# A fixed order of 400 work items on five engines, written anew: an attention and mixture-of-experts layer on eight cores

## The chip, the cores and the metric

One Trainium2 chip, all 8 of its cores. The time of a run is the device time of the slowest core in microseconds (us). The kernel before was timed three times; the profile is of one further execution and shows its slowest core, core 7, unless a row names another.

## The reference, cut to what matters

```
x = L0_attn_summaries                         # (2, 1024, 128) float32
x = x + attn(_layernorm(x))                   # one head, causal, top 8 scores of a row alone, softmax over these
x = x + ffn(_layernorm(x))
# ffn: _rms, 16 heads of 8, q and k each normalised by head, causal softmax attention,
#      projection (columns 0 to 31 set to 0), _rms, 4 experts (gelu, silu and two deeper ones),
#      the best 2 of 4 by token weighted and summed (columns 0 to 31 set to 0)
```

## The kernel before

A batch of 1024 tokens belongs to four cores. Each core works the first attention for all 1024 tokens in 8 tiles of 128, since everyone's keys are needed later, and the second attention and the experts for its own 256 tokens alone, in 2 tiles. The 16 heads of the second attention stand as 8 pairs, and its keys are taken in bf16 parts so that the products stay exact enough.

Each piece of work is an item, a kind and a number. The kinds that this text needs are:

- `idle` (TensorE, L1116): 30, 8, 5 and 5 matmuls on a tile of zeros that nobody reads.
- `fold.0`, `fold.1` (TensorE, L1128 to L1133, taken by ScalarE at L695 to L699): products of weights.
- `ln`, `agg`, `xn`, `xT`, `takeX` (L813, L818, L488, L1064, L703): the first layer norm, its transpose and the copy out of PSUM. `root` (GpSimd, L580, L582) makes the inverse square root.
- `q`, `scores`, `top`, `choose`, `exp`, `select`, `turn`, `av`, `x1` (L1138, L1154, L824, L830, L722, L838, L1162, L1169, L849): the first attention by tile. `x1` is the new residual; one DMA of SyncE for each tile (L569) then copies the core's own 32 rows to `xo`.
- `z`, `zc`, `zT`, `kq`, `v`, `rms`, `kn`, `r1`, `lo`, `more`, `keyT`, `qT` (L857 to L1200; `v` is L1191, `keyT` L1200, `qT` L1071): keys, queries and values of the second attention, in four groups of 256 tokens.
- `m` (TensorE, 22 items, L1223 and L1225) and `mr` (VectorE, 22 items, L902): the scores once, and the largest of each row by a reduction. `most` (GpSimd) writes it beside the queries, `qT2` (L1071) turns them again.
- `s2` (TensorE, 30 items, L1239, with a mask at L1244), `e2` (ScalarE, exponential, L780), `v2` (TensorE, 30 items, L1254): scores the other way round, and their product with the values. Four times `sums`, `back`, `inverse`, `heads` (L924, L1064, L928, L935) bring the result back.
- `y.0`, `y.1`, `y.2` (VectorE, L909, L914, L918): statistics of the core's own rows and their normalisation. `y.0` waits for the landing of all 8 DMAs of L569.
- `x2`, `xfT`, `gate`, `hb`, `act`, `down`, `out` and others (L944 to L1055, L1287, L1297, L803): the end of the attention and the experts.

What sets the order is one string, `SCHEDULE`. Every engine's program is made by a loop over all items of it in which the engine keeps its own; so the string sets the order on each engine, while how items of two engines stand to each other in it has no effect. Items are started strictly in that order on their engine, each after waits on semaphores for its inputs. `item@b` names the PSUM bank (of 8) to which TensorE writes, and from it follows one more wait: for the reader of what was in the bank last (`BEFORE` and `bank_free`). SyncE's order (input DMAs first, then the 8 copies of own rows, then the output) is written out apart from the string. Consecutive TensorE items can differ in how the array is divided: `m`, `qT` and `qT2` use it as 64 x 64, `s2` as 64 x 128, `v2` as 128 x 32, all others whole. In this text a change between these is a change of form.

```
for what, n in ORDER:
    if (what, n) in BEFORE:
        bank_free((what, n))
...
                elif what == "y":

                    if n == 0:
                        dve.wait_ge(own_ready, 16 * NT)
```

Of the kernel before, what the change touches and what calls it, by code (L numbers as in the profile page):

```python
# [162 lines left out]


SCHEDULE = """
idle.0@7 lower.0 root.0 ln.0 ln.1 agg.0 ln.2 ln.3 agg.1 xn.0 root.1 fold.0@2 idle.1@0 idle.2@1 idle.3@3 xn.1 xT.0@4 xn.2 takefold.0 fold.1@6 takeX.0
q.0@4 takefold.1 ln.4 ln.5 takeq.0 xn.3 xT.1@6 ln.6 ln.7 takeX.1 scores.0@2 agg.2 scores.1@0 root.2 top.0 q.1@1 choose.0 top.1 vo.0@3 takeq.1 choose.1
negm.0 negm.1 xn.4 scores.2@4 xn.5 takevo.0 xn.6 xT.2@5 exp.0 xn.7 top.2 exp.1 scores.3@3 takeX.2 select.0 negm.2 select.1 choose.2 turn.0@6 turn.1@0
bias.0 takeT.0 q.2@1 top.3 takeT.1 exp.2 choose.3 av.0@5 takeq.2 av.1@2 rden.0 negm.3 select.2 scores.4@6 rden.1 bias.1 x1.0 exp.3 x1.1 stats.0
scores.5@0 stats.1 top.4 pads.0 pads.1 select.3 scores.6@2 z.0 negm.4 choose.4 zroot.0 exp.4 top.5 values.0 turn.2@5 takeT.2 zc.0 turn.3@6 nqk.0  # L170
negm.5 takeT.3 choose.5 av.2@7 exp.5 scores.7@5 top.6 select.4 negm.6 select.5 av.3@0 choose.6 exp.6 vo.1@1 rden.2 rden.3 x1.2 x1.3 zT.0@7 top.7
takevo.1 turn.4@2 takez.0 turn.5@0 takeT.4 stats.2 negm.7 stats.3 pads.2 v.0@7 select.6 takeT.5 pads.3 kq.0@3 takeV.0 z.1 av.4@2 choose.7 zroot.1
takekq.0 exp.7 turn.6@3 zc.1 rden.4 rms.0 zT.1@1 av.5@0 takez.1 rms.1 x1.4 takeT.6 select.7 kq.1@2 seed.0 rden.5 stats.4 x1.5 turn.7@3 rms.2 takekq.1
stats.5 rms.3 z.2 rms.4 av.6@0 zroot.2 kn.0 takeT.7 rms.5 hi.0 zc.2 rms.6 av.7@7 r1.0 seed.1 rden.6 mid.0 rms.7 rms.8 moreh.0 rms.9 x1.6 kn.1 stats.6
zT.2@1 takez.2 rden.7 v.1@6 lo.0 takeV.1 kq.2@2 x1.7 hi.1 more.0 takekq.2 r1.1 keyT.0@3 moreh.1 mid.1 stats.7 keyT.1@2 rms.10 takeK.0 lo.1 v.2@1
rms.11 qT.0@4 z.3 takeV.2 more.1 zroot.3 seed.2 takeQ.0 qT.1@6 takeK.1 keyT.2@5 rms.12 kn.2 rms.13 keyT.3@3 rms.14 takeK.2 zc.3 m.0@0 takeQ.1 takeK.3
zT.3@4 mr.0 hi.2 m.1@5 takez.3 r1.2 m.2@0 moreh.2 mr.1 kq.3@7 mid.2 v.3@2 takekq.3 mr.2 lo.2 m.3@4 takeV.3 rms.15 most.0 m.4@6 more.2 most.1 rms.16
qT2.0@3 mr.3 seed.3 qT.2@2 most.2 takeQ2.0 qT2.1@1 keyT.4@0 takeQ2.1 rms.17 mr.4 takeK.4 keyT.5@1 kn.3 qT2.2@3 rms.18 takeK.5 s2.0@6 rms.19 takeQ.2
m.5@4 e2.0 takeQ2.2 s2.1@0 mr.5 m.6@2 most.3 hi.3 v2.0@7 e2.1 r1.3 s2.2@4 mr.6 mid.3 m.7@0 e2.2 v2.1 lo.3 mr.7 qT2.3@2 m.8@3 takeQ2.3 most.4 moreh.3
m.9@5 more.3 s2.3@1 mr.8 keyT.6@0 e2.3 keyT.7@2 mr.9 takeK.6 qT.3@1 takeQ.3 takeK.7 s2.4@4 v2.2 most.5 v2.3 y.0 e2.4 m.10@0 sums.0 y.1 s2.5@6 mr.10  # L180
e2.5 m.11@4 qT2.4@2 back.0@3 mr.11 takeQ2.4 m.12@0 e2.6 m.13@6 mr.12 s2.6@4 v2.4@2 v2.5 mr.13 e2.7 s2.7@0 m.14@4 v2.6 inverse.0 mr.14 m.15@0 most.6
qT2.5@7 mr.15 v2.7 takeQ2.5 m.16@4 e2.8 heads.0 s2.8@6 mr.16 m.17@0 mr.17 s2.9@4 e2.9 m.18@6 sums.1 m.19@0 mr.18 most.7 qT2.6@2 m.20@3 takeQ2.6 mr.19
s2.10@5 e2.10 back.1@2 v2.8@7 mr.20 s2.11@0 e2.11 v2.9 v2.10 inverse.1 heads.1 s2.12@5 e2.12 s2.13@0 m.21@3 v2.11 mr.21 e2.13 s2.14@5 v2.12 e2.14
s2.15@0 e2.15 s2.16@2 s2.17@5 root.3 v2.13 e2.16 v2.14 v2.15 e2.17 s2.18@3 s2.19@1 v2.16@0 e2.18 aoT.0@6 qT2.7@5 e2.19 s2.20@3 takeQ2.7 v2.17 e2.20
v2.18 y.2 s2.21@1 takeA.0 s2.22@3 sums.2 e2.21 root.4 s2.23@5 v2.19 x2.0 e2.22 v2.20 proj.0@7 e2.23 s2.24@1 s2.25@3 x2.1 e2.24 v2.21 v2.22 v2.23 e2.25
s2.26@6 s2.27@1 x2.2 e2.26 v2.24 sums.3 v2.25 e2.27 s2.28@3 s2.29@5 e2.28 xfT.0@7 v2.26 v2.27 e2.29 v2.28 takeF.0 v2.29 act.0 back.2@2 hb.0@5 hb.1@3
inverse.2 back.3@6 heads.2 hb.2@1 inverse.3 gate.0@2 act.1 heads.3 hb.3@0 act.2 logits.0 logits.1 base.0 aoT.1@6 hb.4@2 logits.2 takeA.1 logits.3
act.3 hb.5@4 logits.4 act.4 silu.0 win.0 hb.6@5 win.1 act.5 proj.1@3 act.6 hb.7@2 win.2 x2.3 hb.8@4 win.3 act.7 x2.4 hb.9@0 silu.1 act.8 root.5
gtanh.0 hb.10@1 act.9 hb.11@7 x2.5 act.10 hb.12@3 weights.0 act.11 hb.13@5 glu.0 act.12 xfT.1@1 hb.14@6 glu.1 takeF.1 down.0@0 weights.1 act.13
weights.2 act.14 hb.15@1 weights.3 win.4 gate.1@2 weights.4 act.15 hb.16@4 logits.5 weights.5 down.1@6 logits.6 act.16 weights.6 weights.7 hb.17@7  # L190
logits.7 weights.8 hb.18@1 logits.8 hb.19@2 logits.9 out.0 gtanh.1 act.17 hb.20@5 win.5 act.18 win.6 act.19 down.2@3 win.7 weights.9 act.20 weights.10
hb.21@4 weights.11 silu.2 hb.22@7 act.21 out.1 down.3@0 act.22 win.8 out.2 hb.23@5 weights.12 silu.3 hb.24@6 out.3 act.23 weights.13 win.9 hb.25@1
weights.14 act.24 hb.26@0 weights.15 act.25 base.1 hb.27@5 weights.16 act.26 hb.28@3 weights.17 act.27 hb.29@7 glu.2 act.28 down.4@0 glu.3 act.29
out.4 down.5@5 down.6@4 out.5 down.7@0 out.6 out.7
"""


# [1180 lines left out]
```

## Time and profile before

| what | value |
|---|---|
| three runs | 102.49, 102.62, 103.86 us; median 102.62 |
| the profiled execution, whole time | 102.22 us |
| its span, core 7, first to last instruction | 100.4 us |
| spans of the eight cores | 100.0 to 100.4 us |
| TensorE, VectorE, ScalarE, GpSimd busy | 93.8, 80.4, 68.2, 32.9 us |
| chain that ended last, by engine | VectorE 44%, TensorE 40%, issue 7%, DMA 4% |

The span leaves out 1.8 us of the profiled execution that lie before the first and behind the last instruction. Times of instructions below are counted from the span's start. A busy TensorE is not at its peak: its instructions overlap, and how far apart they start tells more than how long each lasts.

### The profile page before, as it was taken

What the parts mean: (1) busy time and instruction counts of PE and PEld (TensorE: products, weight loads), DVE (VectorE), ACT (ScalarE), POOL (GpSimd) and SP (SyncE); (2) the same over time, 40 slices, a digit from 0 to 9 for tenths busy, and PEclk for the clock granted to TensorE, in tenths of its full rate; (3) what the DMA queues carried; (4) which work ended last, traced back from release to release, by engine and by line L of the source; (5) the groups of instructions that cost most, each with busy time, mean ns of one, the idle gap of its engine ahead of it and who ended that gap; (6) DMA issues with size and microseconds to landing.
All of it is one profiled execution on the core that took longest, in us unless ns stands there. A gap on an engine that the chain in (4) does not pass through costs nothing.

```text
span 100.4 us, 3273 instructions; the slowest of 8 cores (100.0 to 100.4 us)
## 1 busy us (share of the span) xinstructions
PE 93.8 (93%) x1266; PEld 71.4 (71%) x1266; DVE 80.4 (80%) x256; ACT 68.2 (68%) x150; POOL 32.9 (33%) x98
## 2 busy tenths in 40 slices
...
DMA packets 2384, 4.19 MB, mean 42 GB/s; under 512 B 320, under 2 KB 1856, under 8 KB 2368
## 3 DMA queue, kind: packets, MB, share of 16 engines
...
q10 hardware_dynamic: 432, 0.34, 1.6%
q8 instruction: 10, 0.16, 0.6%
...
## 4 chain that ended last, share of the span: by engine, by line
DVE 44%; PE 40%; issue 7%; DMA 4%; ACT 1%; DVEq 0%; SPq 0%
DVE mx L902 17%; PE ps L1287 9%; PE ps L1254 8%; PE ps L1239 5%; DVE repl L830 4%; DMA xs<-in_x 4%; PE ps L1223 4%; PE ps L1297 3%; DVE m L824 3%; DVE psel L838 3%; PE ps L1064 2%; DVE val L866 2%; PE ps L1154 2%; DVE st L853 2%; DVE xs L849 1%
## 5 line engine op out<-in xcount | busy, mean ns | idle before, releaser
L902 DVE TENSOR_REDUCE mx<-ps 128x1 f32<-128x768 f32 (+3 forms) x22 | 23.9, 1122 | 2.2 <-PE ps L1225 2.2
L780 ACT ACTIVATE pt<-ps 128x512 f32<-128x512 f32 (+3 forms) x30 | 19.3, 684 | 5.9 <-PE ps L1244 3.9
L1223 PE MATMUL ps<-kst,qst 64*64 64x512 bf16 (+1 forms) x96 | 13.5, 348 | 0.5 <-ACT kst L530 0.3
L1254 PE MATMUL ps<-pt,vg 128*32 128x128 f32 (+3 forms) x240 | 11.4, 301 | 0.0
L722 ACT ACTIVATE prob<-ps,negm 128x128 f32<-128x128 f32 (+7 forms) x8 | 5.8, 743 | 6.3 <-DVE repl L830 6.3
L1239 PEld LDWEIGHTS ps<-qst,kst 64*128 64x128 bf16 x240 | 5.4, 94 | 6.1 <-DVE mx L902 3.1
L1154 PE MATMUL ps<-xT,qT 128*128 128x512 f32 (+3 forms) x24 | 9.1, 502 | 0.3 <-ACT qT L709 0.2
L1169 PEld LDWEIGHTS ps<-vo,pselT 128*128 128x128 f32 x72 | 8.6, 191 | 1.0 <-issue 0.6
L1169 PE MATMUL ps<-vo,pselT 128*128 128x129 f32 x72 | 9.2, 277 | 0.0
L1239 PE MATMUL ps<-qst,kst 64*128 64x64 bf16 (+3 forms) x240 | 8.2, 196 | 0.8 <-DVE mx L902 0.8
L647 POOL CAST pad<-mx 128x8 bf16<-128x8 f32 x8 | 2.0, 251 | 20.1 <-DVE mx L902 20.1
L1225 PE MATMUL ps<-cst,identb 64*64 64x256 bf16 x64 | 8.5, 269 | 0.0
L530 ACT COPY kst<-ps 128x1024 bf16<-128x1024 bf16 x8 | 7.8, 1015 | 0.4 <-PE ps L1200 0.3
L1254 PEld LDWEIGHTS ps<-pt,vg 128*32 128x32 f32 x240 | 5.5, 109 | 2.4 <-issue 0.9
L803 ACT ACTIVATE hid<-ps 128x128 f32<-128x128 f32 x22 | 5.6, 277 | 2.0 <-PE ps L1287 1.7
L1223 PEld LDWEIGHTS ps<-kst,qst 64*64 64x64 bf16 x96 | 4.2, 105 | 3.2 <-ACT kst L530 0.7
L824 DVE MAX8 m<-ps 128x8 f32<-128x128 f32 (+7 forms) x8 | 6.1, 757 | 0.3 <-PE ps L1156 0.3
L1287 PE MATMUL ps<-xfT,w 128*128 128x128 f32 x36 | 6.0, 283 | 0.0
L830 DVE MATCH_REPLACE8 repl<-m,ps 128x128 f32<-128x128 f32 (+7 forms) x8 | 6.0, 748 | 0.0
L1116 PE MATMUL ps<-idle 128*128 128x128 bf16 x48 | 4.9, 287 | 1.0 <-DVE idle L808 1.0
L1154 PEld LDWEIGHTS ps<-xT,qT 128*128 128x128 f32 x24 | 3.9, 190 | 2.7 <-issue 2.3
L838 DVE SCALAR_TENSOR_TENSOR psel<-repl,prob 128x128 f32<-128x128 f32 (+7 forms) x8 | 5.8, 747 | 0.0
...
## 6 DMA issues: line engine op xcount, KB each, us to landing
...
```

Source lines behind the costliest of these rows:

```text
L780: nc.scalar.activation(pt[:, n % NPT, :, :, 0:wdt], two("s2", n, 2 * CH).rearrange("p (a n q) -> p a n q", a=2, n=4)[:, :, :, 0:wdt], ACT. ...
L824: v.max(m8[:, n, :], two("scores", n, P * (n + 1))).then_inc(topped, 1)
L830: v.match_replace(out=repl[:, n % 2, 0:wdt], in_to_replace=m8[:, n, :], in_values=two("scores", n, wdt), imm_value=MARK).then_inc(chosen, 1)
L838: v.scalar_tensor_tensor(out=psel[:, n % 2, 0:wdt], in0=repl[:, n % 2, 0:wdt], scalar=MARK, in1=prob[:, n % 2, 0:wdt], op0=ALU.is_equal, o ...
L902: v.tensor_reduce(mx[:, g, p:p + np_], two("m", n, np_ * keys).rearrange("p (n k) -> p n k", n=np_), AX_X, ALU.max, negate=True).then_inc( ...
L1154: last = mm(bank[:, 0:wdt], qT[:, n * P:(n + 1) * P], xT[:, k0:k0 + wdt], start=True, stop=not diag)
L1169: last = mm(bank_of(what, n)[:, 0:D + 1], pselT[:, n % 2, kb * P:(kb + 1) * P], vo[:, kb, :], start=(kb == 0), stop=(kb == n))
L1223: last = mm(both[rr, at:at + wdt], stack(g)[rr, p + i, :], kst[rr, p + i, k0:k0 + wdt], start=True, stop=not diag)
L1225: last = mm(both[rr, at + wdt - 2 * P:at + wdt], identb[rr, rr], mask_q[rr], start=False, stop=True)
L1239: last = mm(banks[:, a, i, 0:half], kst[rr, p, kb * P:(kb + 1) * P], ql, start=(i == 0), stop=not diag, skip_group_check=True)
L1254: last = mm(bank[32 * i:32 * i + 32, :, at:at + half], vg[:, kb, 4 * quad + i, :], pt[:, n % NPT, :, i, 0:half], start=first, stop=final)
L1287: last = mm(bank_of(what, n)[:, 0:P], wt, rr, start=(q == 0), stop=(q == nr - 1))
```

## The change

The string `SCHEDULE` is replaced. It holds the same items, each once, and each engine runs the same instructions on the same operands; their order differs on every engine but SyncE, and so do the PSUM banks. The first lines of it:

```diff
 SCHEDULE = """
-idle.0@7 lower.0 root.0 ln.0 ln.1 agg.0 ln.2 ln.3 agg.1 xn.0 root.1 fold.0@2 idle.1@0 idle.2@1 idle.3@3 xn.1 xT.0@4 xn.2 takefold.0 fold.1@6 takeX.0
...
+idle.0@0 takefold.0 lower.0 idle.1@1 ln.0 ln.1 takeX.0 agg.0 ln.2 takeq.0 ln.3 agg.1 takefold.1 xn.0 takeX.1 xn.1 xn.2 xn.3 fold.0@3 takeq.1 xT.0@0
...
 """
```

What stands in a row on an engine, at the three places of which the prediction speaks:

TensorE, start of its program, before. L1116 is `idle`, L1128 to L1133 are the two folds, L1064 a transpose of normalised tokens, L1138 the first `q`:

```order
L1116 MATMUL ps<-idle 128x128 x30
L1128 MATMUL ps<-w 128x128
L1129 MATMUL ps<-w 128x1
L1116 MATMUL ps<-idle 128x128 x18
L1064 MATMUL ps<-ident,tmp 128x128 x2
L1132 MATMUL ps<-w 128x128
L1133 MATMUL ps<-w 128x128
L1138 MATMUL ps<-xT,wqk 128x256
```

The same place, changed:

```order
L1116 MATMUL ps<-idle 128x128 x38
L1128 MATMUL ps<-w 128x128
L1129 MATMUL ps<-w 128x1
L1064 MATMUL ps<-ident,tmp 128x128 x2
L1116 MATMUL ps<-idle 128x128 x10
L1138 MATMUL ps<-xT,wqk 128x256
L1132 MATMUL ps<-w 128x128
L1133 MATMUL ps<-w 128x128
```

Ten filler matmuls moved behind the first transposes, eight ahead of the first fold, and the second fold behind the first `q`.

VectorE, up to the first row maxima (L902 is `mr`; L494 normalises the last group, L874 to L878 end `rms`, L544 takes queries), before:

```order
L874 TENSOR_TENSOR scr<-inv 128x48
L876 SCALAR_TENSOR_TENSOR scr<-scr,val 128x48
L878 SCALAR_TENSOR_TENSOR inv<-scr,inv 128x48
L494 TENSOR_SCALAR tmp<-xs,mv,zr 128x128 x2
L544 COPY qst<-ps 128x8x64
L902 TENSOR_REDUCE mx<-ps 128x4
L513 TENSOR_TENSOR kq<-kq,pad 128x384
```

And changed:

```order
L494 TENSOR_SCALAR tmp<-xs,mv,zr 128x128 x2
L874 TENSOR_TENSOR scr<-inv 128x48
L876 SCALAR_TENSOR_TENSOR scr<-scr,val 128x48
L878 SCALAR_TENSOR_TENSOR inv<-scr,inv 128x48
L909 BN_STATS so<-xo 128x6 x2
L914 BN_AGGR mo<-so 128x2 x2
L544 COPY qst<-ps 128x8x64
L902 TENSOR_REDUCE mx<-ps 128x4
```

`y.0` (L909) and `y.1` (L914) moved from behind the twelfth row maximum to ahead of the first.

TensorE around the last `m` item (L1223, L1225), where L1239 and L1244 are `s2`, L1254 is `v2` and L1064 is `back`, before:

```order
L1064 MATMUL ps<-ident,avs 128x128 x2
L1254 MATMUL ps<-pt,vg 32x256 x4
L1239 MATMUL ps<-qst,kst 128x128 x8
L1254 MATMUL ps<-pt,vg 32x256 x8
L1239 MATMUL ps<-qst,kst 128x128 x8
L1244 MATMUL ps<-cst 128x4x32 x2
L1239 MATMUL ps<-qst,kst 128x96 x8
L1244 MATMUL ps<-cst 128x4x32 x2
L1223 MATMUL ps<-kst,qst 64x512 x4
L1225 MATMUL ps<-cst,identb 64x256 x2
L1254 MATMUL ps<-pt,vg 32x256 x4
```

And changed:

```order
L1223 MATMUL ps<-kst,qst 64x512 x4
L1225 MATMUL ps<-cst,identb 64x256 x2
L1064 MATMUL ps<-ident,avs 128x128 x2
L1239 MATMUL ps<-qst,kst 128x96 x8
L1244 MATMUL ps<-cst 128x4x32 x2
L1239 MATMUL ps<-qst,kst 128x64 x8
L1244 MATMUL ps<-cst 128x4x32 x2
L1254 MATMUL ps<-pt,vg 32x256 x8
L1064 MATMUL ps<-ident,avs 128x128 x2
```

`s2.13` (the one of 96 columns) and both of the first two `back` items moved behind the last `m`, and two `s2` and two `v2` items each now stand together.

## Rows read from the trace of the kernel before

**Rows 1.** The page's first part, then the cores view: span and granted clock.
```profile
PE 93.8 (93%) x1266; PEld 71.4 (71%) x1266; DVE 80.4 (80%) x256; ACT 68.2 (68%) x150; POOL 32.9 (33%) x98
...
core 7: 100.4 us, clock 1.000
```

**Rows 2.** The windows view of core 7 by stage: busy time of each engine.
```profile
0.00:8.80 8.80, 7.55 (x63) 6.57 (x63) 3.66 (x20) 3.05 (x8) 3.61 (x21) 1.00 0.57 126
8.80:15.30 6.50, 6.39 (x38) 4.59 (x38) 6.05 (x24) 4.28 (x11) 3.95 (x9) 1.00 0.97 288
15.30:43.20 27.90, 26.31 (x229) 21.63 (x231) 27.13 (x83) 20.21 (x42) 15.24 (x42) 1.00 0.09 33
43.20:73.70 30.50, 29.17 (x511) 17.95 (x510) 28.73 (x51) 21.68 (x38) 7.67 (x22) 1.00 0.01 2
73.70:83.10 9.40, 9.40 (x282) 6.26 (x278) 3.21 (x9) 8.79 (x18) 1.89 (x5) 1.00 0.02 5
83.10:100.40 17.30, 14.99 (x155) 14.44 (x153) 11.64 (x73) 10.15 (x39) 0.55 (x1) 1.00 0.03 9
```

**Rows 3.** Timeline of the start, core 7: start us, us, engine line op.
```profile
0.98 3.38 PE L1116 MATMUL ps<-idle 128*128 128x128 bf16 x30 [0.98 <-DVE idle L808]
...
4.97 1.63 PE L1116 MATMUL ps<-idle 128*128 128x128 bf16 x18
...
6.47 0.50 PE L1064 MATMUL ps<-ident,tmp 128*128 128x128 f32 x2
...
7.00 0.37 ACT L703 COPY xT<-ps 128x256 f32<-128x256 f32 x1 [1.53 <-PE ps L1064]
...
7.43 0.70 PE L1138 MATMUL ps<-xT,wqk 128*128 128x256 f32 x2
...
8.16 0.47 ACT L709 ACTIVATE qT<-ps,bqk 128x256 f32<-128x256 f32 x1 [0.28 <-PE ps L1138]
...
8.78 0.46 PE L1154 MATMUL ps<-xT,qT 128*128 128x128 f32 x2 [0.18 <-ACT qT L709]
```

**Rows 4.** Timeline of VectorE, core 7, around the eighth `x1` and the first `mr`.
```profile
38.28 0.34 DVE L849 SCALAR_TENSOR_TENSOR xs<-ps,rden,xq 128x128 f32<-128x128 f32 x1
...
44.27 1.23 DVE L902 TENSOR_REDUCE mx<-ps 128x4 f32<-128x1024 f32 x1 [0.20 <-PE ps L1225]
```

**Rows 5.** Groups by form: L909 and L914; then the source view of L569.
```profile
L909 DVE BATCH_NORM_STATS2 so<-xo 128x6 f32<-128x128 f32 x2 | 0.5, 281 | 0.0
L914 DVE BATCH_NORM_AGGREGATE mo<-so 128x2 f32<-128x6 f32 x2 | 0.2, 161 | 0.0
...
DMA to landing us min/median/max: 1.7/1.8/2.6
```

**Rows 6.** Timeline of TensorE, core 7: starts inside a form and across forms.
```profile
47.09 0.61 PE L1191 MATMUL ps<-w,zTs 128*128 128x128 f32 x4
47.63 0.30 PE L1223 MATMUL ps<-kst,qst 64*64 64x256 bf16 x2
...
62.30 0.27 PE L1225 MATMUL ps<-cst,identb 64*64 64x256 bf16 x2
62.41 0.59 PE L1223 MATMUL ps<-kst,qst 64*64 64x512 bf16 x4
62.84 0.27 PE L1225 MATMUL ps<-cst,identb 64*64 64x256 bf16 x2
63.05 0.29 PE L1239 MATMUL ps<-qst,kst 64*128 64x64 bf16 x8
...
70.83 0.44 PE L1064 MATMUL ps<-ident,avs 128*128 128x128 f32 x2
71.20 0.64 PE L1254 MATMUL ps<-pt,vg 128*32 128x256 f32 x8
...
73.39 0.33 PE L1239 MATMUL ps<-qst,kst 64*128 64x96 bf16 x8
...
73.71 0.62 PE L1223 MATMUL ps<-kst,qst 64*64 64x512 bf16 x4
```

More of the change, by code:

```diff
@@ L170 @@
[L170 to L193, printed above, removed]
@@ L194 @@
-out.4 down.5@5 down.6@4 out.5 down.7@0 out.6 out.7
+idle.0@0 takefold.0 lower.0 idle.1@1 ln.0 ln.1 takeX.0 agg.0 ln.2 takeq.0 ln.3 agg.1 takefold.1 xn.0 takeX.1 xn.1 xn.2 xn.3 fold.0@3 takeq.1 xT.0@0
+exp.0 idle.2@3 idle.3@3 exp.1 root.0 root.1 values.0 root.2 q.0@6 negm.0 negm.1 pads.0 ln.4 ln.5 ln.6 ln.7 negm.2 takevo.0 takeX.2 fold.1@5 agg.2
+top.0 takeT.0 exp.2 takeT.1 takeq.2 xT.1@3 choose.0 scores.0@6 scores.1@0 q.1@4 vo.0@1 exp.3 top.1 takeT.2 exp.4 scores.2@5 choose.1 xn.4 xn.5 xn.6
+xn.7 bias.0 xT.2@7 takeT.3 takevo.1 scores.3@3 exp.5 select.0 takeT.4 top.2 turn.0@4 turn.1@1 select.1 choose.2 top.3 choose.3 rden.0 q.2@6 select.2
```

28 lines of the change are left out of this document (25 added, 3 removed).

## The prediction

> **What bounds the kernel now.** I read the page's busy times first, then the windows view cut at stage borders, then the timeline at the three places where the change moves something, and last the waits. TensorE is busy for 93.8 of 100.4 us, VectorE for 80.4 [rows 1]. The page alone would make TensorE the bound; the windows tell more [rows 2]. Up to 8.8 us the kernel waits for its inputs. From 8.8 to 43.2 us VectorE is busy for 6.05 + 27.13 = 33.2 of 34.4 us, so it leaves 1.2 us idle, and TensorE 1.7: both are nearly full, and VectorE is the tighter. From 43.2 to 73.7 us, the stretch of the row maxima, VectorE has 28.73 of 30.50 and TensorE 29.17: 1.8 and 1.3 us idle. From 73.7 to 83.1 us TensorE has no idle time at all, and behind it come the experts, a short chain with little freedom. So the end is: TensorE's fixed work, plus what its changes of form cost, plus its idle time, and the idle time between 8.8 and 83.1 us is only 0.11 + 1.59 + 1.33 + 0 = 3.0 us [rows 2]. No order whatever can win more than these 3.0 us plus the forms there, and it loses wherever it opens a new hole. I do the sum as this ledger of TensorE.
>
> **The work.** It is the same instructions on the same operands; other PSUM banks cost nothing by themselves. Zero, and I see no reason for another sign.
>
> **The start (0 to 8.8 us).** `xT.0` starts at 6.47 us behind a chain of input, statistics and GpSimd's root, which the change leaves in its order. The filler matmuls ran ahead of it in the hole before; now 38 run in a row, the first fold follows, and behind that TensorE stands still until `xT.0`: about a microsecond, which costs nothing while the chain is the later one. Behind `xT.0` come ten fillers now. `q.0` waits for ScalarE's copy, 7.00 to 7.37 us, and starts at 7.43. The 18 fillers from 4.97 to 6.47 us took 1.50 us; the first eight at the pace of the first 30 (3.17 us / 30 = 0.106 us) would take 0.85, which leaves 0.65 us for ten. From 6.80 us they end at 7.45: just in time, at worst (0.083 us each) 0.2 late. The second fold took no more than the 0.63 us from 6.80 to 7.43 and now stands behind `q.0` (0.53 us long): `xT.1` comes at 8.6 at the latest, its two transposes end near 8.8, and `scores.0`, which starts at 8.78 behind ScalarE's copy of `q.0` (8.16 to 8.63), is not later [rows 3]. I take 0, between -0.1 and +0.3. From `scores.0` to `scores.4` TensorE's order is unchanged.
>
> **The changes of form.** Inside one form an item follows the last instruction of the one before after 0.11 us (62.30 to 62.41), across forms after 0.21 us (62.84 to 63.05) [rows 6]. A change of form costs 0.10 us. Counted over the whole order there were 69 of them and there are 63: 44 between the first `m` and the last before and 37 now, 20 and 21 from there to `xfT.0`, 5 elsewhere in both. Six fewer are -0.6 us where TensorE is what the end waits for. If its idle time swallows all of them (it could where VectorE binds), they are worth 0.
>
> What the change of form is: by the Trainium skill, TensorEngine Tiling (Array Packing), Key Properties, a switch of the tiling mode "drains the TensorE". Each instruction's own tail in the row (0.27 us long, the next 0.11 behind it) would be 0.16 us, so six drained switches would be worth 1.0 us by that rule; the rows show 0.10, and the sum goes by the row.
>
> **Idle time ahead of the first `m` (15.3 to 43.2 us).** `v.2` moves from ahead of the first `m` to behind it: from 47.09 to 47.63 us four such matmuls took 0.54, less one change of form 0.44 us [rows 6]. This is taken out where VectorE, not TensorE, decides (27.13 of 27.90 us), so it comes back as idle time: +0.44. On VectorE `y.0` and `y.1` move ahead of the first `mr`: 0.5 + 0.2 = 0.7 us busy [rows 5] on an engine with 0.8 us of idle time in this stretch [rows 2]. So the first `mr` comes later by up to 0.7 us, and the `m` items that wait for its banks with it; between nothing and 0.7 I take half, +0.35, since VectorE's freed 0.7 us come back behind the twelfth `mr` and TensorE has its own 1.3 us of slack in between. `y.0` waits for the landing of the last row copy as well. It lands 1.8 us behind its issue (1.7 to 2.6) [rows 5], and the eighth `x1` ended at 38.6 us, 5.6 us ahead of the first `mr` at 44.27 [rows 4]. In the changed order, VectorE has two statistics with their sums, five operations of `rms`, three copies and two normalisations between `x1.7` and `y.0`, several microseconds: hidden, at nothing. Together +0.8 us of idle time, between -1.0 (a third of the present 3.0 goes) and +1.8 (VectorE's 0.7 in full and another hole as long as the `v.2` one, twice).
>
> **Behind the last `m` (to `xfT.0`).** `s2.13` (73.39 to 73.71, 0.32 with its change of form, 0.22 without) and two `back` items (70.83 to 71.20, 0.27 each without) [rows 6] now stand behind it: 0.22 + 0.54 + one change of form 0.10 = 0.86 us more in the stretch without idle time. It isn't a loss of its own, since the same work is missing ahead of the last `m`; it means that the last `m` must come 0.86 us earlier to break even, and the row maxima can give that only if VectorE lets them: `inverse.0`/`heads.0` or their like and the `y` pair no longer stand between them. In the ledger it is 0, with the range above.
>
> **Sum.** 0 + 0 - 0.6 + 0.8 = +0.2 us on the span of 100.4, so 100.6 us, and 102.4 for the profiled execution (102.22). That one lies 0.4 below the median of the runs, 102.62. Forecast: 102.62 + 0.2 = 102.8 us, no difference that can be measured; what can be told from no change here is about 2%, 2.05 us.
>
> **Rivals.**
> *The late clock, slower.* TensorE's fillers show its two levels, 1.2 and 2.4 GHz: a filler each 0.106 us up to 4.15 us, and a faster pace in the course of the 18 from 4.97 us on [rows 3]; each stage behind it shows a granted clock of 1.00 [rows 2]. Before, TensorE worked without a break until the clock rose. Now there is the standstill of about a microsecond ahead of `xT.0`. Core 7 worked for 4.0 us at the low level (0.98 to 4.97 us) before the rise. If on some core the clock has not risen before the hole, and it takes as much again behind it, then the low level lasts from 6.47 to 10.5 us. These 4.0 us hold half the work, 2.0 us are lost, less some 0.5 that TensorE waits there now (0.18 before `scores.0` and the like): +1.5 us, 104.3. It decides once TensorE is still at the low level when `scores.0` starts, and since the slowest core counts, one core is enough. For it: the hole is new. Against it: by then TensorE has worked for more than 4 us without a break, as long as it did before the rise on core 7. Chance 0.12.
>
> By the Trainium skill, TensorE: Matmul & The Clock Gate, Part 1, the default state is throttled, activity releases it, and the point of the change differs from run to run by some 500 ns. That supports the mechanism; the rows of core 7 agree with the step from slow to fast, and no row shows what a hole does.
>
> *The grouping pays in full, faster.* Two `s2` and two `v2` in a row let ScalarE's exponential of one run beside the other's matmuls, so TensorE's waits fall as well as its forms: -0.6, and of the 1.33 us idle at 43.2 to 73.7 half, -0.7, and nothing lost ahead: 101.3 us. For it: 1.3 us idle next to a VectorE that also idles for 1.8 cannot be load alone. Against it: the end of this gain still needs VectorE to be earlier, and its load is unchanged. Chance 0.2.
>
> *The landing on the path, slower.* If the eighth `x1` comes a microsecond or more later than 38.3 us, as the later `scores.7` may make it, `y.0` can hold VectorE ahead of the first `mr` for part of the 1.8 us, with everything behind it: +1.0, 103.8. It needs all of the several microseconds of cover to shrink below 1.8. Chance 0.06.
>
> *It changes nothing in a run.* One fixed order is compiled; if it was chosen over several arrivals of the transfers, it may gain in executions unlike this profile and nothing in this one: 102.6. In the number it can't be told from the forecast; they share 0.62.
>
> **Numbers.** The forecast's own range is 101.9 to 103.6. The range over the cases reaches from near the second rival to the clock's price, 101.6 to 104.3. Faster by over 2% (below 100.6) would need nearly all of the 3.0 us: 0.03. Slower by over 2% (above 104.7) needs the clock rival and a second loss: 0.07. Within 2%: 0.90.
>
> **What would show it.** Right: `scores.0` near 8.8 us on core after core; first `mr` 0 to 0.7 us later than 44.27; last `m` some half microsecond earlier than 73.71; no idle TensorE from there to `xfT.0`; its idle time from 8.8 to 83 us between 3 and 4.5 us. Wrong: a `q.0` or `scores.0` at half pace (clock), an idle VectorE ahead of L909 (landing), or TensorE idle for under 2 us in all (the grouping).

## The result: 1.2% less, outside the predicted range

| what | kernel before | kernel after |
|---|---|---|
| median of the runs compared | 102.62 us | 101.08 us (101.03 to 102.28, four runs) |
| ratio, with its 95% interval | | 0.9876 [0.9829, 0.9922] |
| the same kernel, twelve more executions | 102.53 us | 102.19 us (100.96 to 102.56), 0.9916 [0.9882, 0.9951] |

The forecast was 102.8 us, no difference; its own range ended at 101.9, and that over all cases at 101.6. The kernel after is faster by more than its interval, though by less than 2%. Twelve further executions show something that the first four hide: about half of them come near 101.05 us and half near 102.3. What the second half is stands with the fifth experiment.

The first part of the page after, and the cores view of its slowest core, answer to [rows 1]:

```profile
PE 92.0 (93%) x1266; PEld 71.2 (72%) x1266; DVE 79.8 (80%) x256; ACT 67.4 (68%) x150; POOL 33.3 (34%) x98
...
PE 41%; DVE 29%; POOL 11%; issue 8%; DMA 4%; ACT 3%; DVEq 0%; SPq 0%; POOLq 0%; ACTq 0%
...
core 1: 99.2 us, clock 1.000
```

TensorE is busy for 1.8 us less. In the chain that ended last VectorE had 44% and has 29%. The windows view of core 1, cut at the same events as [rows 2] (the columns are the stretch, then busy time of TensorE, its weight loads, VectorE, ScalarE, GpSimd, the granted clock, the DMA share, GB/s):

```profile
8.80:15.30 6.50, 6.48 (x39) 4.65 (x37) 6.36 (x26) 4.61 (x12) 4.65 (x13) 1.00 1.00 290
15.30:42.80 27.50, 25.72 (x225) 21.18 (x227) 26.09 (x82) 19.50 (x40) 13.27 (x36) 1.00 0.10 35
42.80:72.10 29.30, 28.52 (x510) 17.86 (x502) 27.94 (x48) 21.57 (x39) 9.26 (x24) 1.00 0.01 3
72.10:82.20 10.10, 10.10 (x296) 7.06 (x292) 4.41 (x14) 9.14 (x19) 1.00 (x3) 1.00 0.02 5
82.20:99.20 17.00, 14.69 (x155) 14.31 (x153) 11.47 (x73) 10.13 (x38) 0.58 (x1) 1.00 0.04 10
```

From 8.8 us to `xfT.0` TensorE stands idle for 0.02 + 1.78 + 0.78 + 0 = 2.6 us, against 3.0 before. The prediction had put 3.8 there. Ahead of the first `m` VectorE is busy for 1.0 us less (26.09 against 27.13, with both cuts a little behind the first `m`), and the `y` pair, which starts at 43.01 us, is not yet in it. Half of this, 0.55 us, is one line: the three instructions of L870 take 1.09 us there in the kernel before and 0.54 after. That is the first hint at the cause: the same instruction does not take the same time in both orders.

These are the starts that bound the stretches on core 1 after (timeline of TensorE: `scores.4`, first `m`, last `m`, `xfT.0`):

```profile
15.32 0.70 PE L1154 MATMUL ps<-xT,qT 128*128 128x512 f32 x1
...
42.74 0.28 PE L1223 MATMUL ps<-kst,qst 64*64 64x256 bf16 x2
...
72.09 0.62 PE L1223 MATMUL ps<-kst,qst 64*64 64x512 bf16 x4
...
82.18 0.33 PE L1064 MATMUL ps<-ident,xf 128*128 128x128 f32 x1
```

Read in this way on every core, and taken as a median over the eight, they give the table on which all that follows rests. "The end" is the end of TensorE's last instruction; VectorE's last one ends 0.36 us behind it (0.8 in best11 and best13), and the output's transfer follows. Up to `scores.4` the cores of one execution differ by half a microsecond and more, with the arrival of their inputs; from `scores.4` on the eight agree within 0.06 us in nearly every kernel here (b_rms has 0.08, best11 0.11, best13 0.15), so that a tenth of a microsecond can be read from one trace, where whole times, the slowest of eight cores, need many. The last column is the whole time, as a ratio to the kernel before in executions beside it; for after, a_zc3, a_v2 and b_start it holds the late cores of the fifth experiment as well.

| kernel | `scores.4` to first `m` | to first `mr` (L902) | first to last `m` | to `xfT.0` | to the end | sum | whole time |
|---|---|---|---|---|---|---|---|
| before | 27.89 | 29.00 | 30.55 | 9.33 | 15.04 | 82.81 | 1 |
| after | 27.42 | 28.67 | 29.34 | 10.08 | 14.71 | 81.56 | 0.9876 |
| a_zc3 | 27.43 | 29.14 | 29.80 | 10.08 | 14.71 | 82.02 | 0.9965 |
| a_v2 | 27.65 | 28.75 | 29.23 | 10.09 | 14.71 | 81.68 | 0.9910 |
| b_y1 | 27.89 | 29.21 | 30.74 | 9.33 | 15.04 | 83.01 | 1.0029 |
| b_y2 | 27.89 | 29.36 | 30.90 | 9.33 | 15.04 | 83.16 | 1.0036 |
| b_rms | 27.83 | 28.93 | 30.54 | 9.33 | 15.04 | 82.75 | 1.0012 |
| h_late | 27.89 | 29.38 | 29.56 | 10.09 | 14.71 | 82.24 | 0.9942 |
| h_tail | 27.89 | 28.99 | 30.54 | 9.33 | 14.94 | 82.71 | 0.9989 |
| s_moret | 27.43 | 28.68 | 29.34 | 12.03 | 14.71 | 83.50 | 1.0065 |
| s_morem | 27.42 | 28.68 | 30.88 | 10.08 | 14.71 | 83.10 | 1.0025 |
| s_more3 | 27.43 | 28.69 | 29.60 | 10.08 | 14.71 | 81.83 | 0.9882 |
| b_pool | 28.88 | 29.98 | 30.62 | 9.33 | 15.04 | 83.87 | 1.0103 |
| b_bias | 27.90 | 29.01 | 30.55 | 9.33 | 15.04 | 82.82 | 0.9995 |
| b_start | 27.89 | 29.00 | 30.55 | 9.33 | 15.04 | 82.81 | 1.0076 |
| best11 | 27.70 | 29.27 | 30.14 | 9.44 | 15.72 | 83.01 | 1.0117 |
| best13 | 27.68 | 28.76 | 29.72 | 9.44 | 15.87 | 82.70 | 1.0117 |

The change gains 1.25 us: 0.47 ahead of the first `m`, 1.21 from there to the last, gives back 0.75 behind it, and gains 0.33 in the experts. after2, a_start and a_start2 of the fifth experiment have the row of the kernel after within 0.02 us.

### The profile page after: what moved, and what is told of

Read it like the earlier page. It is cut to its first block, busy times and chain, and to the rows that moved or that the text cites. A ratio compares the mean times of both kernels' runs of the same rounds, so it can differ in the third digit from the quotient of the medians.

```text
span 99.2 us, 3267 instructions; the slowest of 8 cores (98.6 to 99.2 us)
## 1 busy us (share of the span) xinstructions
PE 92.0 (93%) x1266; PEld 71.2 (72%) x1266; DVE 79.8 (80%) x256; ACT 67.4 (68%) x150; POOL 33.3 (34%) x98
## 4 chain that ended last, share of the span: by engine, by line
PE 41%; DVE 29%; POOL 11%; issue 8%; DMA 4%; ACT 3%; DVEq 0%; SPq 0%; POOLq 0%; ACTq 0%
PE ps L1254 10%; PE ps L1287 9%; DVE mx L902 7%; DVE repl L830 6%; PE ps L1239 5%; PE ps L1223 5%; DMA xs<-in_x 4%; DVE psel L838 4%; PE ps L1297 4%; DVE m L824 3%; PE ps L1200 2%; PE ps L1064 2%; PE ps L1071 2%; POOL kq L503 2%; POOL tmp L494 2%
## 5 line engine op out<-in xcount | busy, mean ns | idle before, releaser
L902 DVE TENSOR_REDUCE mx<-ps 128x1 f32<-128x768 f32 (+3 forms) x22 | 23.7, 1120 | 1.2 <-PE ps L1225 1.0
L1223 PE MATMUL ps<-kst,qst 64*64 64x512 bf16 (+1 forms) x96 | 13.6, 349 | 0.1
L1254 PE MATMUL ps<-pt,vg 128*32 128x128 f32 (+3 forms) x240 | 10.5, 299 | 0.1
L1225 PE MATMUL ps<-cst,identb 64*64 64x256 bf16 x64 | 8.4, 269 | 0.0
L1239 PEld LDWEIGHTS ps<-qst,kst 64*128 64x128 bf16 x240 | 5.4, 94 | 4.2 <-DVE mx L902 2.0
L1239 PE MATMUL ps<-qst,kst 64*128 64x64 bf16 (+3 forms) x240 | 8.1, 196 | 0.2
L1254 PEld LDWEIGHTS ps<-pt,vg 128*32 128x32 f32 x240 | 5.7, 109 | 2.4 <-ACT pt L780 0.5
L729 ACT COPY pselT<-ps 128x128 f32<-128x128 f32 (+7 forms) x8 | 5.1, 638 | 3.3 <-PE ps L1162 3.3
L1223 PEld LDWEIGHTS ps<-kst,qst 64*64 64x64 bf16 x96 | 4.1, 105 | 3.2 <-DVE mx L902 0.9
L838 DVE SCALAR_TENSOR_TENSOR psel<-repl,prob 128x128 f32<-128x128 f32 (+7 forms) x8 | 6.0, 744 | 0.0
L1116 PE MATMUL ps<-idle 128*128 128x128 bf16 x48 | 4.6, 281 | 1.0 <-DVE idle L808 1.0
```

The costliest lines, as they stand in the source:

```text
L838: v.scalar_tensor_tensor(out=psel[:, n % 2, 0:wdt], in0=repl[:, n % 2, 0:wdt], scalar=MARK, in1=prob[:, n % 2, 0:wdt], op0=ALU.is_equal, o ...
L902: v.tensor_reduce(mx[:, g, p:p + np_], two("m", n, np_ * keys).rearrange("p (n k) -> p n k", n=np_), AX_X, ALU.max, negate=True).then_inc( ...
L1223: last = mm(both[rr, at:at + wdt], stack(g)[rr, p + i, :], kst[rr, p + i, k0:k0 + wdt], start=True, stop=not diag)
L1225: last = mm(both[rr, at + wdt - 2 * P:at + wdt], identb[rr, rr], mask_q[rr], start=False, stop=True)
L1239: last = mm(banks[:, a, i, 0:half], kst[rr, p, kb * P:(kb + 1) * P], ql, start=(i == 0), stop=not diag, skip_group_check=True)
L1254: last = mm(bank[32 * i:32 * i + 32, :, at:at + half], vg[:, kb, 4 * quad + i, :], pt[:, n % NPT, :, i, 0:half], start=first, stop=final)
```

## The experiments

All edits are in the string `SCHEDULE`; no instruction is added or taken away. Names that begin with b_ or h_ start from the kernel before, a_ from the kernel after, s_ from a_start (fifth experiment). The replay that some expectations name is a model that plays an order through with the durations and waits of two traces.

### 1. Where `zc.3` stands among the others: a_zc3

```diff
-... takeQ.0 zc.3 rms.12 rms.13 rms.14 v2.5 m.18@3 y.0 y.1 ...
+... takeQ.0 rms.12 rms.13 rms.14 zc.3 v2.5 m.18@3 y.0 y.1 ...
```

> The kernel after, with zc.3 (VectorE, L494, two operations) moved from ahead of rms.12 to behind rms.14, where it stands in the kernel before. Blocking theory: there it meets GpSimd's L503 (0.89 us), its second operation grows from about 0.34 to about 0.88 us as in the kernel before, the first mr comes 0.4 to 0.5 us later than in the kernel after, and the whole is 0.4 to 0.5 us longer: 101.5 us if the kernel after is 101.05. Load theory (what an item costs is its own work, wherever it stands): the same two operations on the same engine ahead of the same first mr, no change, 101.05 within 0.1.

Timeline of VectorE and then of GpSimd, core 1 of the kernel after:

```profile
40.96 0.19 DVE L870 TENSOR_SCALAR val<-val 128x48 f32<-128x48 f32 x1
...
41.89 0.60 DVE L494 TENSOR_SCALAR tmp<-xs,mv,zr 128x128 f32<-128x128 f32 x2 [0.17 <-POOL zr L636]
...
43.01 0.48 DVE L909 BATCH_NORM_STATS2 so<-xo 128x6 f32<-128x128 f32 x2
...
44.00 1.22 DVE L902 TENSOR_REDUCE mx<-ps 128x4 f32<-128x1024 f32 x1
...
43.17 0.85 POOL L503 TENSOR_TENSOR kq<-kq,inv 128x384 f32<-128x384 f32 x1 [1.32 <-DVE inv L878]
```

And of a_zc3, core 1:

```profile
42.16 1.13 DVE L494 TENSOR_SCALAR tmp<-xs,mv,zr 128x128 f32<-128x128 f32 x2
43.21 0.47 DVE L909 BATCH_NORM_STATS2 so<-xo 128x6 f32<-128x128 f32 x2
...
42.32 0.89 POOL L503 TENSOR_TENSOR kq<-kq,inv 128x384 f32<-128x384 f32 x1 [0.72 <-DVE inv L878]
```

The pair L494 takes 0.60 us where GpSimd has nothing to do, and 1.13 us where L503 starts within it: its second operation does not get on until L503 (42.32 + 0.89 = 43.21) has ended. From `scores.4` to the end it costs 82.02 - 81.56 = 0.46 us, where the blocking theory had said 0.4 to 0.5 and the load theory nothing. L909 and L902 run beside L503 or its like without any stretch, and what they read is not the reason alone, since L909 reads SBUF as L494 does.

By the Trainium skill, SBUF — State Buffer, Who interferes with whom, VectorE and GpSimd share a pair of SBUF ports. A copy or a `tensor_scalar` can enter a 2-port mode; whichever of the two engines issues first then has the pair for its whole instruction, and the other "fully blocks". A `tensor_reduce`, by the same section, never contends on trn2. By that rule L494, a `tensor_scalar` from SBUF to SBUF, waits for L503, and L902 does not wait; the traces agree in both, with 1.13 against 0.60 us and an L902 of 1.22 us either way.

The kernel before has the same two kinds of stretch ahead of its first `mr` (core 7, VectorE, then GpSimd):

```profile
40.43 0.58 DVE L870 TENSOR_SCALAR val<-val 128x48 f32<-128x48 f32 x1
...
42.60 1.13 DVE L494 TENSOR_SCALAR tmp<-xs,mv,zr 128x128 f32<-128x128 f32 x2
...
40.30 0.67 POOL L518 TENSOR_TENSOR pad<-kq,pad 128x256 bf16<-128x256 f32 x1 [2.09 <-ACT pad L758]
...
42.76 0.89 POOL L503 TENSOR_TENSOR kq<-kq,inv 128x384 f32<-128x384 f32 x1 [0.32 <-DVE inv L878]
```

### 2. The `y` pair ahead of the first `mr`: b_y1 and b_y2

The step by which the prediction reached +0.35 us, made alone. In the kernel before the pair stands behind the tenth row maximum, not the twelfth. b_y1 puts the pair ahead of `zc.3`, b_y2 behind it:

```diff
-... rms.14 takeK.2 zc.3 m.0@0 ...
+... rms.14 y.0 y.1 takeK.2 zc.3 m.0@0 ...
...
+... rms.14 takeK.2 zc.3 y.0 y.1 m.0@0 ...
```

> The kernel before, with y.0 and y.1 (VectorE, L909, L914, 0.7 us busy) moved from behind the twelfth mr to behind rms.14 and ahead of zc.3, so ahead of the first mr. The prediction's step: first mr later by 0.35 to 0.7 us, and the whole by 0 to 0.7, 102.6 + 0.35. Blocking theory: the y pair runs in time in which VectorE would otherwise stand blocked behind GpSimd's L503, zc.3 then starts near that one's end and takes about 0.6 us for the pair in place of 1.13; first mr 0 to 0.2 us later than 44.27, and the whole 102.6, between -0.1 and +0.2.

> The kernel before, with the same y.0 and y.1 one item later, behind zc.3: the same load ahead of the first mr as in b_y1. Blocking theory: zc.3 still stretches (pair 1.13 us) and the y pair comes on top of it: first mr 0.5 to 0.6 us later than in the kernel before, the whole +0.45 (0.3 to 0.6), and slower than b_y1 by 0.3 to 0.5. Load theory: b_y1 and b_y2 equal.

VectorE on core 7 of b_y1:

```profile
42.47 0.48 DVE L909 BATCH_NORM_STATS2 so<-xo 128x6 f32<-128x128 f32 x2
42.98 0.25 DVE L914 BATCH_NORM_AGGREGATE mo<-so 128x2 f32<-128x6 f32 x2
43.15 0.95 DVE L494 TENSOR_SCALAR tmp<-xs,mv,zr 128x128 f32<-128x128 f32 x2
```

b_y1 costs 0.20 us from `scores.4` on, b_y2 0.35 (1.0029 and 1.0036 in whole times). The same load at the same side of the first `mr` does not cost the same, so the load theory fails again, but the gap is 0.15 and not 0.3 to 0.5. In b_y2 the pair L494 takes 1.13 us as before. In b_y1 it starts in the last third of L503 and still stretches to 0.95 us beside it and GpSimd's next operation. The term of the prediction, half of 0.7, was near.

### 3. `v.2` back ahead of the first `m`: a_v2

TensorE's items; ScalarE's `takeV.2` moves with it, to behind `takekq.2`:

```diff
-... keyT.0@1 ... m.0@2 zT.3@5 v.2@4 m.1@6 ...
+... keyT.0@1 v.2@4 ... m.0@2 zT.3@5 m.1@6 ...
```

> The kernel after, with v.2 (TensorE, four matmuls, 0.44 us and a change of form) moved from behind the first m to ahead of keyT.1, as in the kernel before, and its copy takeV.2 on ScalarE to behind takekq.2. The prediction's ledger: the time ahead of the first m is VectorE's, so v.2 is free there and costs 0.44 us behind it; moved back, the whole is 0.44 us shorter: 100.6. The replay with VectorE's order and the blocking in it: TensorE has enough slack in both places, 0 within 0.1: first m and last m where the kernel after has them.

The sum rises by 0.12 us where the prediction's ledger says -0.44: the first `m` comes 0.23 us later, and first to last `m` gets shorter by only 0.11. The windows view of that last stretch, core 3, first of the kernel after and then of a_v2, shows why (columns as above):

```profile
42.60:71.95 29.35, 28.57 (x512) 17.91 (x504) 27.99 (x48) 21.63 (x39) 9.26 (x24) 1.00 0.01 3
...
42.81:72.04 29.23, 28.15 (x504) 17.52 (x496) 27.91 (x47) 21.40 (x37) 9.28 (x24) 1.00 0.01 3
```

Without `v.2` TensorE is busy for 0.42 us less and idle for 0.30 us more (1.08 against 0.78). Behind the first `m`, `v.2` lay for the most part in time in which TensorE waits anyway.

### 4. Halves of the change: h_late and h_tail

Both are the kernel before up to a moment of its profile and the kernel after behind it. They are an exact cut by items, 44.0 us for the first and 84.0 us for the second.

> The kernel before up to 44.0 us (every item that starts ahead of the first mr in its profile, in its order), and the rest of all items in the order of the kernel after. It has the order of after in the row maxima, behind the last m and in the experts, and the order of before ahead of them. From scores.4 to the end the kernel before takes 82.81 us, the kernel after 81.56. If the gain is made in the late part (forms, grouping, experts): 81.9 to 82.0, with the first m at 27.89. If it is mostly VectorE's blocking ahead of the first mr, 82.4 to 82.6.

> The kernel before up to 84.0 us, and the items that start behind that in the order of the kernel after: only the order of the experts is changed. If the 0.33 us that the stretch from xfT.0 to the end lost are made by the order there: 14.7 us for this stretch in place of 15.04, the whole 0.3 less. If they come from what is done ahead of it (the balancing between engines at xfT.0): 15.04, no change. The replay gives 0.12 less.

Neither theory's number came: h_late has 82.24 us, between the two. It keeps 0.57 of the 1.25 us; so the order ahead of the first `mr` is worth 0.68 (82.24 to 81.56), partly there and partly in the row maxima behind. The windows view between first and last `m`, core 3, of the kernel before and of h_late:

```profile
43.03:73.58 30.55, 29.22 (x514) 18.00 (x512) 28.76 (x51) 21.74 (x38) 7.70 (x22) 1.00 0.01 2
...
42.73:72.28 29.55, 28.30 (x498) 17.49 (x496) 28.22 (x47) 21.21 (x37) 8.91 (x24) 1.00 0.01 2
```

TensorE's idle time there is 1.33 us before and 1.25 in h_late; the rest of the 1.0 us is busy time. 0.76 of it are the three items that moved behind the last `m`, at the prediction's prices, and 0.16 are left for seven changes of form fewer. h_tail gains 0.10: the order of the experts makes a third of the 0.33 us, the rest is there in h_late and not in h_tail. What makes it stays open.

### 5. The late cores: after2, a_start, b_start, a_start2

after2 is the kernel after unchanged. a_start gives TensorE's first eight items the order of the kernel before, b_start gives the kernel before those of the kernel after:

```diff
-idle.0 idle.1 fold.0 xT.0 idle.2 idle.3 q.0 fold.1 xT.1
+idle.0 fold.0 idle.1 idle.2 idle.3 xT.0 fold.1 q.0 xT.1
```

> The kernel after, unchanged, for the share of its executions in which a single core comes 1.3 to 1.6 us later than the other seven. In the trace of a_v2 such cores (2, 4, 6) had the low clock up to about 10 us (q.0 took 1.17 us in place of 0.70) and reached scores.4 at 16.5 us in place of 15.0. Clock theory (the new place of the fillers makes it frequent): 4 to 8 of 12 executions near 102.4, the others near 101.05. Chance theory (the four executions of the kernel after, one of them at 102.28, are its rule, and a_v2 and a_zc3 got more by their own edits): at most 2 or 3 of 12.

> The kernel after, with TensorE's first eight items in the order of the kernel before (idle.0, fold.0, idle.1, idle.2, idle.3, xT.0, fold.1, q.0), everything else as after. Clock theory: no standstill of about a microsecond ahead of xT.0, so late cores become as rare as in the kernel before (0 to 2 of 12), the others stay near 101.05. If the place of the fillers has nothing to do with it: the same share of late executions as after2.

> The kernel before with TensorE's first eight items in the order of the kernel after (38 fillers, first fold, xT.0, ten fillers, q.0, second fold) and ScalarE's copy of q.0 ahead of that of the second fold. Clock theory: in a third to two thirds of the executions one core or more has the low clock until about 10 us and comes 1.3 to 1.6 us late, so times near 104.0 stand beside times near 102.5; in the kernel before they are 3 in 62. From scores.4 to the end nothing changes, 82.8 us. Rival (something else in the order of after makes them): late executions as rare as in the kernel before.

> a_start once more, for more executions of it: the four so far were 101.19 to 101.36, with no late core. If the late cores come from the new place of the fillers alone, at most 1 or 2 of 12 have one and the median is 101.2, against 102.2 for the kernel after over 12 executions; if a_start was lucky in four, its share is near one half and its median near 102.2.

a_start2 is a_start once more, unchanged. An execution is counted as late when one core or a few are 1.1 us or more behind the middle of the others. With the start of the kernel after: 29 of 52 (after 1 of 4, after2 7 of 12, a_zc3 8 of 12, a_v2 5 of 12, b_start 8 of 12). With the start of the kernel before, on the kernel after and its variants: 1 of 31 (a_start 0 of 4, a_start2 1 of 7, s_moret 0 of 4, s_morem 0 of 10, s_more3 0 of 6); the kernel before itself beside these runs: 7 of 125. The other edits of the kernel before, all with its start, have 9 of 69 (b_bias alone 3 of 14), and the two searched orders of the eighth experiment, with the same start, 5 of 23. So it is 29 of 52 with the one start and 22 of 248 with the other. The median of b_start is 104.12 us, that of a_start 101.22 us with 0.988 [0.9863, 0.9896], of a_start2 101.24 us with 0.9859 [0.9815, 0.9904].

TensorE's timeline in one execution of after2, core 7 (late, span 100.6 us):

```profile
5.54 0.42 PE L1129 MATMUL ps<-w 128*128 128x1 f32 x2
6.67 0.66 PE L1064 MATMUL ps<-ident,tmp 128*128 128x128 f32 x2 [0.70 <-DVE tmp L488]
7.12 1.27 PE L1116 MATMUL ps<-idle 128*128 128x128 bf16 x10
8.19 1.17 PE L1138 MATMUL ps<-xT,wqk 128*128 128x256 f32 x2
...
10.30 0.39 PE L1154 MATMUL ps<-xT,qT 128*128 128x128 f32 x2
```

and core 1 of the same execution (span 99.4 us):

```profile
5.48 0.28 PE L1129 MATMUL ps<-w 128*128 128x1 f32 x2
6.30 0.49 PE L1064 MATMUL ps<-ident,tmp 128*128 128x128 f32 x2 [0.54 <-DVE tmp L488]
6.63 0.72 PE L1116 MATMUL ps<-idle 128*128 128x128 bf16 x10
7.26 0.70 PE L1138 MATMUL ps<-xT,wqk 128*128 128x256 f32 x2
...
8.52 0.49 PE L1154 MATMUL ps<-xT,qT 128*128 128x128 f32 x2
```

On core 1 the two instructions just ahead of the standstill already take 0.28 us; on core 7 they take 0.42, and then ten fillers take 1.27 in place of 0.72 and `q.0` 1.17 in place of 0.70, up to about 10 us: the low level of the clock. The column of the granted clock shows 1.000 for both cores, so only the durations tell it. This is the rival "the late clock" of the prediction, in its mechanism and nearly in its price (1.3 us where it had 1.5). It decides by core and by execution: the standstill does no harm where the clock has risen ahead of it. On core 1 of the kernel after it lasts 1.33 us, behind a pair L1129 of 0.28 us, and the ten fillers behind it take 0.72:

```profile
4.99 0.28 PE L1129 MATMUL ps<-w 128*128 128x1 f32 x2
6.60 0.49 PE L1064 MATMUL ps<-ident,tmp 128*128 128x128 f32 x2 [1.33 <-DVE tmp L488]
6.93 0.72 PE L1116 MATMUL ps<-idle 128*128 128x128 bf16 x10
```

The profiles of the five kernels with this start have forty cores. In the five that are late the last instruction ahead of the standstill took 0.35 us (0.25 at the high level), and the standstill lasted 0.32 to 0.70 us; seven more cores took 0.31 to 0.35 us there, with standstills of 0.18 to 0.62 us, and were not late. So the low level ahead of the standstill is needed and not enough, and what decides between these stays open. The rare late cores of the other start look alike: core 5 of b_y1 stands idle for 0.31 us ahead of its first fold, and its `q.0` takes 1.06 us. b_start has 0.3 us more in its other executions too (102.7 to 103.0), since `scores.4` comes half a microsecond later in it. On core 0 its `xT.1` waits 0.52 us for ScalarE's copy of the second fold (L699): both write bank 6, and the fold now stands just ahead of it.

### 6. What a change of form costs: s_moret and s_morem

Both reorder TensorE's items in a_start: 16 more changes of form behind the last `m`, and 7 more ahead of it. A place in the first (the kernel after, then s_moret):

```diff
-m.21 back.0 s2.13 s2.14 v2.11 v2.12 back.1 s2.15 s2.16 s2.17 v2.13 v2.14 v2.15 qT2.7 s2.18 s2.19 s2.20 v2.16 v2.17 v2.18
+m.21 back.0 s2.13 v2.11 s2.14 v2.12 back.1 s2.15 s2.16 v2.13 s2.17 v2.14 qT2.7 s2.18 v2.15 s2.19 v2.16 s2.20 v2.17 s2.21 v2.18
```

> a_start with TensorE's s2 and v2 items behind the last m alternating again: 16 more changes of form between the last m and xfT.0, the same items, nothing else. Prediction's step (a change of form costs 0.10 us where TensorE has no idle time): last m to xfT.0 10.08 + 1.6 to 1.7 = 11.7 to 11.8 us, whole 101.2 + 1.65 = 102.9. Drain rule (0.16 each): 12.6 us and 103.8. Forms worth nothing (hidden in each item's own tail): 10.08 us and 101.2.

> a_start with TensorE's items between the first m and the last in an order with 7 more changes of form (44 there, as many as in the kernel before, in place of 37), chosen so that by waits alone nothing becomes later. Prediction's step, 0.10 us each in full: first m to last m 29.34 + 0.7 = 30.05 us. Idle time takes them in: 29.34. The replay, in which later matmuls also push VectorE's row maxima: 30.6, so more than their own cost.

Last `m` to `xfT.0` goes from 10.08 to 12.03 us: 1.94 / 16 = 0.12 us for each. The prediction's 0.10 was short by a fifth, and the 0.16 of a drained array too long by a third. The 0.12 contains whatever two `s2` or two `v2` items save by standing together, too. Ahead of the last `m` seven changes cost 1.54 us. The windows view from first to last `m` of s_morem, core 3:

```profile
42.55:73.42 30.87, 29.42 (x512) 17.98 (x504) 28.19 (x48) 21.73 (x39) 9.41 (x24) 1.00 0.01 2
```

Against 28.57 us in the kernel after (a_start has the same) TensorE is busy for 0.85 us more, which is 0.12 for each of the seven again, and idle for 0.67 us more, 1.45 against 0.78. The second part is no price of a form: an order that moves an `m` item moves its `mr` too, and what waits for that.

### 7. Does a stretch always cost: b_rms and s_more3

b_rms takes the stretch of L870 out of the kernel before with one swap; s_more3 takes those of L891 and L892 out of the row maxima. VectorE's items:

```diff
-... stats.7 rms.10 rms.11 z.3 more.1 takeQ.0 ...
+... stats.7 z.3 rms.10 rms.11 more.1 takeQ.0 ...
...
-... moreh.3 mr.6 more.3 mr.7 mr.8 ...
+... moreh.3 mr.6 mr.7 more.3 mr.8 ...
```

> The kernel before with z.3 (VectorE, L857, two short operations) moved from behind rms.11 to ahead of rms.10. Blocking theory: rms.11 (L870) begins 0.3 us later, near the end of GpSimd's L518, and is stretched by at most 0.1 us where the kernel before has 0.40; more.1 (L892) ends and qT.1 starts up to 0.3 us earlier, and the first m and the whole gain up to 0.3 if nothing else holds the first m. The replay: stretch gone, but ScalarE's key copies hold the first m, so 0 to +0.1. Load theory: 0.

> a_start with more.3 (VectorE, L891, L892) moved from ahead of mr.7 to behind it. In a_start the two copies are stretched there by 0.5 us beside GpSimd's L518 and L519 (54.33 to 55.09 us). Every stretched microsecond counts (VectorE bounds the row maxima): 0.48 and 0.43 us become 0.21 and 0.19, first m to last m 0.3 to 0.5 us shorter than 29.34. Only stretches count that somebody waits for: keyT.6, which waits for more.3, then comes later in place of earlier, and the replay gives first m to last m 0.15 us longer.

b_rms, VectorE on core 7:

```profile
40.25 0.32 DVE L870 TENSOR_SCALAR val<-val 128x48 f32<-128x48 f32 x1
40.49 0.21 DVE L891 COPY pad<-pad 128x256 bf16<-128x256 bf16 x1
40.63 0.42 DVE L892 COPY pad<-pad 128x128 bf16<-128x128 bf16 x1
```

L870 falls from 0.58 to 0.32 us and L892 rises to 0.42 beside the next GpSimd operation: 0.06 us are left of the gain. In s_more3 both stretches are gone:

```profile
55.76 0.22 DVE L891 COPY pad<-pad 128x256 bf16<-128x256 bf16 x1
55.90 0.19 DVE L892 COPY pad<-pad 128x128 bf16<-128x128 bf16 x1
```

and the kernel is 0.27 us slower than the kernel after from `scores.4` on. TensorE's `keyT.6` needs both copies, and they come later: in s_more3 it starts at 56.18 us, behind 0.20 us of idle time, and in a_start at 55.35 without any. A stretch costs what its end holds up, not its length.

### 8. GpSimd alone, and a search: b_pool, b_bias, best11, best13

b_pool has another order on GpSimd and nowhere else, b_bias one item of it moved (`bias.1` from behind `negm.3` to ahead of `nqk.0`).

> The kernel before with only GpSimd's order changed (the clearing of pads.0 to pads.3, values.0, lower.0, nqk.0, bias.1 and zroot.0 at other places); TensorE, VectorE and ScalarE keep theirs. Blocking theory: VectorE's and GpSimd's operations meet in other pairs; a replay with waits of one for the other as the traces show them gives 0.3 to 0.4 us less, from scores.4 to the end 82.45 in place of 82.81. Load theory: GpSimd is busy a third of the time, no change (a replay without the waits: 0.00).

> The kernel before with one GpSimd item moved: bias.1 (L661, 1.2 us, the sum that x1.4 to x1.7 need) from behind negm.3 to behind values.0, ahead of nqk.0. Blocking theory: the long operation then runs beside other VectorE operations, and the items behind it (nqk.0, negm.5) wait as well; the replay with the waits gives 1.06 us more, from scores.4 to the end 83.9 in place of 82.81. Load theory: 0.00, since nothing on GpSimd or behind it becomes late by order alone.

Both went against my replay: b_pool is 1.06 us slower (1.0103 [1.0087, 1.0119]) where it said 0.4 faster, b_bias the same (0.9995 [0.9981, 1.001]) where it said 1.06 slower. The load theory fails for b_pool as well: an engine that is busy for a third of the time costs 1% by its order alone. Its GpSimd and ScalarE timelines, core 7:

```profile
12.99 2.49 POOL L661 TENSOR_TENSOR xq<-xq,bvo 128x512 f32<-128x512 f32 x2
15.56 0.38 POOL L639 TENSOR_SCALAR negm<-m 128x1 f32<-128x1 f32 x1
...
16.03 0.69 ACT L722 ACTIVATE prob<-ps,negm 128x512 f32<-128x512 f32 x1 [1.29 <-POOL negm L639]
```

`negm.3`, 0.38 us long, now stands behind two long additions, and ScalarE waits 1.29 us for it. That is order, not blocking.

> A new order of TensorE's, VectorE's and ScalarE's items, GpSimd's as in the kernel after and TensorE's first eight as in the kernel before, found by a search over a replay of the trace that charges a change of form with 0.10 us and lets VectorE and GpSimd wait for each other as the traces show. The replay gives 1.5 us less than a_start from scores.4 to the end (80.0 in place of 81.55). If the replay's terms hold: 99.7 us, 2.7% below the kernel before. If its error is as large as for the kernel with the changed GpSimd order (1.4 us there): 101.2, no gain over a_start.

> A second order from the same search with another start of its random moves; the replay gives the same 1.5 us less than a_start, with no stretched operation on VectorE ahead of the first m. Expected 99.7 us if the replay's terms hold, 101.2 if its error is 1.4 us as before. That both come out alike would say that the error is small; far apart, that it is made by pairs that the replay has wrong.

They came out at 103.86 and 103.60 us, both 1.0117 [1.008, 1.0154] of the kernel before, 1.45 and 1.15 us over a_start from `scores.4` to TensorE's last instruction (1.9 and 1.55 to VectorE's), where the replay had promised 1.5 less. The replay knew durations and pairings from two orders; a search over it finds the orders in which it is wrong. They show no better kernel, and that the causes found here do not yet add up to a model that could choose one.

## Why the prediction was wrong

Its steps, in its order:

- **What bounds the kernel** held: nothing idle behind the last `m`, few idle microseconds elsewhere.
- **The work** moved as said; **the start** cost nothing on the cores that were not late.
- **The changes of form**, -0.6 us: right in sign. At 0.12 us, as s_moret and s_morem measure for changes that are added, six would be -0.7. What the six fewer gave is less sure. Between first and last `m`, where seven fell away, TensorE's busy time fell by 0.65 us; the three items that left and `v.2` that came make 0.32 of it, and 0.33 are left for the seven (0.16 in h_late). Why they gave less than the added ones cost stays open.
- **Idle time, +0.8 us: the step that failed.** It should have been about -0.45, the 2.6 us after against the 3.0 of [rows 2]: TensorE is idle for 0.2 us more ahead of the first `m` and for 0.55 less behind it. Its first half, `v.2`, was taken to be +0.44 as if the whole of it had to come back as idle time; a_v2 shows the move to be worth -0.12, since most of it went into time in which TensorE waited anyway. Its second half, the `y` pair, was +0.35, and b_y1 and b_y2 measure +0.20 and +0.35 (its pair came from behind the tenth `mr`, not the twelfth, which changes nothing in this). What was left out altogether is the third, -0.45: in the same place `zc.3` moved away from GpSimd's L503. No row of the prediction showed how long L494 or L503 takes. I had priced VectorE's operations by their place in one profile, where L494 took 1.13 us for two that take 0.60 undisturbed.
- **Behind the last `m`**, +0.86 against a measured 0.75, and no idle time, as said.
- The 0.33 us in the experts had no term at all; for them the sum had silently taken zero.

Forms at the price of s_moret, `v.2`, `y`, `zc.3` and experts make -0.7 - 0.1 + 0.2 - 0.45 - 0.3 = -1.35, against -1.25 measured. The agreement is no proof: the term of the forms is not shown in this size for the changes that fell away, the terms were measured on different kernels, and single edits in full engines do not add (the half before the first `mr` is worth 0.68 by h_late, of which these edits explain 0.35; the other half of it stays open).

**The rivals.** "The grouping pays in full", 101.3 us, came nearest; it had a chance of 0.2, and the range then left it out. Its place was wrong in part: more of the gain lies ahead of the first `mr` than it had. "The late clock" came true too, in half of the executions and on top of the gain: 101.08 + 1.3 = 102.4, the second group of after2. It had 0.12. "The landing on the path" did not happen: L909 starts in the kernel after without idle time ahead of it, as its row in the first experiment shows.
